# Adding gated expert rows in memory with the scatter, in a one-core transformer block with a mixture of experts

### What is the reference?

```python
# h = layernorm(x) * (1 + cb) + sb ;  xt = h.reshape(-1, D)
logits = xt @ Wr + br
probs, idx = jax.lax.top_k(softmax(logits), 2)
probs = probs / probs.sum(axis=-1, keepdims=True)
h = einsum('td,edf->etf', xt, W1) + b1[:, None, :]
h = layernorm(relu(h), g1, be1)
y = einsum('etf,efd->etd', h, W2) + b2[:, None, :]
y = layernorm(relu(y), g2, be2)
gate = (one_hot(idx, E) * probs[..., None]).sum(axis=1)
ffn = einsum('te,etd->td', gate, y)
x = x + gb * ffn
```

### Which lines change?

The gates of a token are stored behind its row in `hrows` and come with the gather; in the loop VectorE picks the gate of each row's choice (two operations for four tiles) and multiplies it into the row's factor (one small operation per tile). The scatter goes to the output tensor itself and adds: first choices to rows that hold the residual with the shift, second choices to rows of zeros, padding rows to 512 spare rows. A scatter waits for the one four before it. Residual and zeros are written by SyncE's queue around the start of the loop. At the end four transfers from HBM to HBM add the second half to the first. The shift (gate times be2) is computed before the loop, in four products of 128x512. `hrows` is written by plain transfers, with sb added by GpSimd, and no longer by preset and accumulation. The number of weight buffers WS goes from 4 to 6, and some small work (three of eight scalings of W2, the table of experts) goes to GpSimd.

```diff
-WS = 4
+WS = 6
+HW = 2 * D + TOP
+WP = 3
+SHB = (6, 0, 4, 5)
+UG = 4
+SPARE = 4
+CH = 4
+CW = 2048
...
+            for g in range(G):
+                sp.wait_ge(h2_add, g + 1)
+                sp.wait_ge(gates_ok, 1)
+                sp.dma_start(hrows[g * TG * P:(g + 1) * TG * P, 0:D + TOP].rearrange("(t p) d -> p t d", p=P),
+                             H2x[:, g * TG:(g + 1) * TG, :]).then_inc(s_h, 16)
+            def residual_out(g):
+                sp.wait_ge(sh_ok, g + 1)
+                for b in range(g * BG, (g + 1) * BG):
+                    sp.dma_start(out_v[:, b * C:(b + 1) * C, :], x1[:, b * C:(b + 1) * C, :]).then_inc(s_base, 16)
...
-            for u in range(U):
-                sp.wait_ge(s_res[u], 16 * len(range(u, NS, U)))
-            for g in range(G):
-                for k in (1, 0):
-                    sp.dma_start(Y[:, k, g * TG:(g + 1) * TG, :],
-                                 results[k * T + g * TG * P:k * T + (g + 1) * TG * P, :]
-                                 .rearrange("(t p) d -> p t d", p=P)).then_inc(s_y[k][g], 16)
-            for b in range(B):
-                sp.wait_ge(f_out, b + 1)
-                sp.dma_start(out_v[:, b * C:(b + 1) * C, :], xn[:, b * C:(b + 1) * C, :]).then_inc(s_out, 16)
-            sp.wait_ge(s_out, 16 * B)
+            sp.wait_ge(s_last, 16 * CH)
...
             def send(t):
-                gp.indirect_dma_start(results, bass.IndirectOffsetOnAxis(into[:, t:t + 1], 0),
-                                      yo[:, t % U, :], None).then_inc(s_res[t % U], 16)
+                gp.indirect_dma_start(out, bass.IndirectOffsetOnAxis(into[:, t:t + 1], 0),
+                                      yo[:, t % U, :], None, compute_op=ALU.add).then_inc(s_res[t % U], 16)
...
                 gp.wait_ge(l_yb, t + 1)
+                if t >= SPARE:
+                    gp.wait_ge(s_res[(t - SPARE) % U], 16 + (t - SPARE) // U * 16)
                 send(t)
+            for u in range(U):
+                gp.wait_ge(s_res[u], 16 * len(range(u, NS, U)))
+            n = T * D // CW // CH
+            first, second = (out[k * T:(k + 1) * T, :].rearrange("(a r) d -> a (r d)", r=CW // D) for k in range(2))
+            for i in range(CH):
+                gp.dma_start(first[i * n:(i + 1) * n, :], second[i * n:(i + 1) * n, :], accum_op=ALU.add, max_dma_last_dim=4 * CW).then_inc(s_last, 16)
...
+            def slot_gates(t):
+                n = min(UG, NS - t)
+                for i in range(t, t + n):
+                    ve.wait_ge(s_xg[i % UX], i // UX * 16 + 16)
+                me.then(v.tensor_tensor(gs2[:, 0:n, :], XG[:, t % UX:t % UX + n, D:D + TOP], rankmask[:, t:t + n, :], ALU.mult))
+                v.tensor_tensor(num[:, t:t + n], gs2[:, 0:n, 0], gs2[:, 0:n, 1], ALU.add).then_inc(num_ok, 1)
...
+            def gated(t):
+                ve.wait_ge(num_ok, t // UG + 1)
+                ve.wait_ge(l_rstd, t + 2)
+                v.tensor_tensor(rg[:, t % U:t % U + 1], rss[:, (t + 1) % U, 0:1], num[:, t:t + 1], ALU.mult).then_inc(l_gate, 1)
...
-                v.scalar_tensor_tensor(yo[:, t % U, :], yr[:, t % U, :], rss[:, (t + 1) % U, 0:1],
-                                       XG[:, t % UX, D:2 * D], ALU.mult, ALU.mult).then_inc(l_yb, 1)
+                v.scalar_tensor_tensor(yo[:, t % U, :], yr[:, t % U, :], rg[:, t % U:t % U + 1],
+                                       XG[:, t % UX, D + TOP:HW], ALU.mult, ALU.mult).then_inc(l_yb, 1)
...
+            def shift(g):
+                if g == 0:
+                    pe.wait_ge(gt_cp, 1)
+                    pe.wait_ge(be2_ok, C)
+                    pe.wait_ge(h2_ok, G)
+                    pe.wait_ge(rows_ok, 1)
+                mm(ps[:, SHB[g], :], GT[:, :], be2x[:, g * BG:(g + 1) * BG, :, :].rearrange("p b c d -> p (b c d)"),
+                   start=True, stop=True).then_inc(sh_mm, 1)
```

More of the change, by code:

```diff
@@ L63 @@
 K_CTR = K_B + B
-K_N = K_CTR + P
+K_MSK = K_CTR + P
+K_N = K_MSK + NT
 A_C, A_MOD, A_N = 0, B, B + 6 * D
@@ L113, in constants, with build @@
     return c.astype(np.float32)
-def build(nc, x, packa, packb, packl, rowpack, b2, bo, br, W1, W2, g2, be2, const, out, modrows, hrows, results):
+def build(nc, x, packa, packb, packl, rowpack, b2, bo, br, W1, W2, g2, be2, const, out, modrows, hrows):
     ctx = ExitStack()
@@ L136, in build @@
         spare = cst[:, K_SP:K_SP + NS]
+        tilemask = cst[:, K_MSK:K_MSK + NT]
         X = sb("X", [P, NT, D])
@@ L159, in build @@
         g2b = sb("g2b", [P, E, D])
-        be2s = sb("be2s", [E, D])
-        be2g = sb("be2g", [E, B, D])
+        be2t = sb("be2t", [P, D])
+        gw = sb("gw", [P, NT, TOP, E])
         G2 = sb("G2", [P, NT, E])
-        GT = sb("GT", [E, T])
+        GT = sb("GT", [P, P])
         b1x = sb("b1x", [96, P], BF16)
@@ L181, in build @@
         rowt = sb("rowt", [96, 3, 2, D])
-        MB = sb("MB", [P, B, 3, D])
+        MB = sb("MB", [P, B, 4, D])
         st = sb("st", [P, NT, 6])
@@ L192, in build @@
         AD = sb("AD", [P, B, 2, D])
+        be2x = AD[:, :, :, :]
         mx8 = sb("mx8", [P, B, 8])
@@ L207, in build @@
         VT = sb("VT", [P, B, DK])
-        H2 = sb("H2", [P, NT, D])
+        H2x = sb("H2x", [P, NT, D + TOP])
+        H2, gate = H2x[:, :, 0:D], H2x[:, :, D:D + TOP]
         x1T = X[:, :, :]
@@ L226, in build @@
             "p (j n) -> p j n", j=NT * TOP)
-        tw, toki = sb("tw", [P, 3, NS]), sb("toki", [P, NS], U32)
+        tw, toki = sb("tw", [P, 2, NS]), sb("toki", [P, NS], U32)
         token = sb("token", [P, NS], U32)
@@ L230, in build @@
         dm, ed, e1 = (sb(n, [P, NT]) for n in ("dm", "ed", "e1"))
-        gate = sb("gate", [P, TOP, NT])
         Mb = sb("Mb", [P, NT, E], BF16)
@@ L235, in build @@
         cmpl = sb("cmpl", [P, E, E])
-        cmps = sb("cmps", [1, NS, E - 1])
-        etab = sb("etab", [1, NS], I32)
+        rankmask = sb("rankmask", [P, NS, TOP])
+        gs2, num = sb("gs2", [P, UG, TOP]), sb("num", [P, NS])
+        cmps = sb("cmps", [1, E - 1, NS])
+        etabf, etab = sb("etabf", [1, NS]), sb("etab", [1, NS], I32)
+        zero = sb("zero", [P, D])
         reuse = QK[:, :, :, :].rearrange("p b c n -> p (b c n)")
@@ L257, in build @@
         s_pl, s_b2, s_w2, s_g2 = sem("s_pl"), sem("s_b2"), sem("s_w2"), sem("s_g2")
-        s_modw, s_modr = sem("s_modw"), [sem(f"s_modr{n}") for n in range(3)]
+        s_modw, s_modr = sem("s_modw"), [sem(f"s_modr{n}") for n in range(4)]
         s_h, off_ok = sem("s_h"), sem("off_ok")
@@ L286, in build @@
         l_m, l_m2, l_v, l_var, l_aggr, l_std, l_rstd = (sem(n) for n in ("l_m", "l_m2", "l_v", "l_var", "l_aggr", "l_std", "l_rstd"))
-        l_y, l_yrelu, l_yst, l_yg, l_yb = (sem(n) for n in ("l_y", "l_yrelu", "l_yst", "l_yg", "l_yb"))
+        l_y, l_yrelu, l_yst, l_yg, l_yb, l_gate = (sem(n) for n in ("l_y", "l_yrelu", "l_yst", "l_yg", "l_yb", "l_gate"))
         s_res = [sem(f"s_res{u}") for u in range(U)]
-        s_y = [[sem(f"s_y{k}{g}") for g in range(G)] for k in range(TOP)]
-        f_gate, f_sum, f_out, s_out = sem("f_gate"), sem("f_sum"), sem("f_out"), sem("s_out")
-        dm_ok, gt_mm, gt_cp, sh_mm, sh_ok = (sem(n) for n in ("dm_ok", "gt_mm", "gt_cp", "sh_mm", "sh_ok"))
+        dm_ok, gt_mm, gt_cp, sh_mm, sh_ok, num_ok = (sem(n) for n in ("dm_ok", "gt_mm", "gt_cp", "sh_mm", "sh_ok", "num_ok"))
+        be2_ok, h2_add, g2_ok, nt_ok, s_last, s_base = (sem(n) for n in ("be2_ok", "h2_add", "g2_ok", "nt_ok", "s_last", "s_base"))
         class Steps:
@@ L311, in build @@
         x_v = x.rearrange("b (c p) d -> p (b c) d", p=P)
-        out_v = out.rearrange("b (c p) d -> p (b c) d", p=P)
+        out_v = out[0:T, :].rearrange("(t p) d -> p t d", p=P)
         def experts(kind, t):
@@ L344, in _ @@
             sp.wait_ge(s_modw, 16)
-            for n, k in enumerate((0, 1, 3)):
+            for n, k in enumerate((0, 1, 3, 2)):
                 sp.dma_start(MB[:, :, n, :], modrows[:, k, :].rearrange("(a b) d -> a b d", a=1).broadcast_to([P, B, D])).then_inc(s_modr[n], 16)
-            sp.dma_start(hrows.rearrange("(b s) d -> b s d", b=B),
-                         modrows[:, 2:4, :].rearrange("b (a k) d -> b a (k d)", a=1).broadcast_to([B, S, 2 * D])).then_inc(s_pre, 16)
-            sp.dma_start(be2s[:, :], be2).then_inc(s_b2, 16)
+                if n == 1:
+                    sp.dma_start(be2t[:, :], be2).then_inc(s_b2, 16)
+            sp.dma_start(hrows.rearrange("(b s) d -> b s d", b=B)[:, :, D + TOP:HW],
+                         modrows[:, 3:4, :].broadcast_to([B, S, D])).then_inc(s_pre, 16)
             sp.dma_start(g2b[:, :, :].rearrange("p e d -> p (e d)"),
                          g2.rearrange("(a e) d -> a (e d)", a=1).broadcast_to([P, E * D])).then_inc(s_g2, 16)
+            for g in range(G):
[7 more added lines that the diff above has]
+                    sp.dma_start(out_v[:, b * C:(b + 1) * C, :], x1[:, b * C:(b + 1) * C, :]).then_inc(s_base, 16)
+            sp.wait_ge(ready, 4)
```

(169 more changed lines are left out.)

20 lines of the change are left out of this document (11 added, 9 removed).

### Where does the old version spend its time?

One profiled execution on the slowest core, in us unless ns is written; L12 is line 12 of the kernel. 1 busy time (PEld: TensorE's weight loads), 2 busy tenths in 40 slices (PEclk: granted clock), 3 DMA queues, 4 the chain that ended last, 5 costly groups with the idle time before them and its releaser, 6 DMA issues.

```text
span 188.8 us, 4685 instructions
## 1 busy us (share of the span) xinstructions
PE 165.1 (87%) x1246; PEld 146.7 (78%) x1246; DVE 153.5 (81%) x633; ACT 132.9 (70%) x390; POOL 98.1 (52%) x112
## 2 busy tenths in 40 slices
PE   0689999989999988999999999999999999849800
PEld 0367887879986537999999999999999999736700
DVE  0689998969689996599998999899989998962394
ACT  3425565695799993688887888888878888641650
POOL 5024004734073067777877778777777777550000
PEclk9999999999999985999999999999999999985555
DMA  5899388670049238776576766666756661103954
GB/s 180 300 276 290 84 202 246 200 211 10 0 43 153 30 103 287 201 221 204 194 208 183 210 181 211 179 184 179 214 188 181 168 198 55 49 28 118 268 156 139
DMA packets 26690, 31.76 MB, mean 168 GB/s; under 512 B 2601, under 2 KB 18257, under 8 KB 26666
## 3 DMA queue, kind: packets, MB, share of 16 engines
q1 hardware_dynamic: 21434, 22.75, 41.9%
q0 software_dynamic: 5232, 8.72, 18.5%
HBM read 26.79 MB, written 6.77 MB: 178 GB/s over the span
## 4 chain that ended last, share of the span: by engine, by line
PE 73%; DVE 12%; DMA 6%; issue 3%; ACT 2%; POOL 2%; DVEq 1%; SPq 1%; POOLq 0%; ACTq 0%
PE ps L1237 19%; PE ps L1246 17%; PE ps L1231 5%; PE ps L1283 4%; DMA X<-x 4%; PE ps L1226 4%; PE ps L1051 4%; PE ps L1090 3%; PE ps L1122 2%; DVE QK L1014 2%; PE ps L1252 2%; PE ps L1081 2%; PE ps L1074 2%; PE ps L1037 2%; DMA wide<-hrows,token 2%
## 5 line engine op out<-in xcount | busy, mean ns | idle before, releaser
L437 POOL DMA_INDIRECT wide<-hrows,token x39 | 38.1, 976 | 19.9 <-issue 10.4
L440 POOL DMA_INDIRECT results<-AD,into x39 | 39.2, 1006 | 14.7 <-issue 9.2
L1237 PE MATMUL ps<-QK,w1s 128*128 128x128 f32 x312 | 42.8, 282 | 0.0
L1237 PEld LDWEIGHTS ps<-QK,w1s 128*128 128x128 f32 x312 | 41.5, 198 | 1.3 <-issue 0.2
L1246 PE MATMUL ps<-w2x,QK 128*128 x312 | 41.3, 275 | 0.0
L1246 PEld LDWEIGHTS ps<-w2x,QK 128*128 128x128 f32 x312 | 38.0, 191 | 0.0
L595 ACT ACTIVATE QK<-ps 128x512 f32<-128x512 f32 x39 | 23.3, 597 | 10.0 <-PE ps L1237 10.0
L609 ACT ACTIVATE QK<-QK 128x512 f32<-128x512 f32 x39 | 24.5, 628 | 0.0
L940 DVE TENSOR_TENSOR QK<-QK 128x256 f32<-128x256 f32 x39 | 16.4, 419 | 1.8 <-ACT QK L609 1.8
L925 DVE BATCH_NORM_STATS2 yst<-TTx 128x6 f32<-128x128 f32 x39 | 11.5, 294 | 5.0 <-ACT TTx L599 0.9
L1231 PE MATMUL ps<-oneb,b1x 96*128 x39 | 15.4, 394 | 0.0
(11 more groups left out here) (195 smaller groups left out, 331.1 us busy)
## 6 DMA issues: line engine op xcount, KB each, us to landing
w1s<-W SPq DMA_DIRECT2D x39, 256.0 KB
hrows<-modrows SPq DMA_DIRECT2D x1, 2048.0 KB
QK<-results SPq DMA_DIRECT2D x8, 256.0 KB, 5.7
MB<-modrows SPq DMA_DIRECT2D x3, 512.0 KB, 7.3
X<-x SPq DMA_DIRECT2D x4, 256.0 KB, 7.2
hrows<-H POOLq DMA_DIRECT2D x4, 256.0 KB, 5.9
out<-xn SPq DMA_DIRECT2D x8, 128.0 KB, 1.8
cst<-const SPq DMA_DIRECT2D x1, 979.0 KB, 7.2
```

The costliest lines, as they stand in the source:

```text
L437: gp.indirect_dma_start(XG[:, t % UX, :], None, hrows, bass.IndirectOffsetOnAxis(token[:, t:t + 1], 0)).then_inc(s_xg[t % UX], 16)
L440: gp.indirect_dma_start(results, bass.IndirectOffsetOnAxis(into[:, t:t + 1], 0), yo[:, t % U, :], None).then_inc(s_res[t % U], 16)
L1237: ins = mm(ps[:, t % 2, c * P:(c + 1) * P], w1s[:, t % WS, c * P:(c + 1) * P], xT[:, t % 2, :], start=False, stop=c == FC - 1, skip_group_ ...
```

### How long did it take before?

| | |
|---|---|
| median of 3 runs | 191.59 us (190.16 to 191.74) |
| profiled execution: its time, its span | 190.58 us, 188.8 us |
| TensorE busy in the span | 165.1 us (87%) |
| VectorE | 153.5 us (81%) |
| ScalarE | 132.9 us (70%) |
| GpSimd | 98.1 us (52%) |
| mean granted clock of TensorE | 0.927 |
| DMA traffic | 31.76 MB, 168 GB/s |

### Did it help?

The kernel now needs 11.8% more time.

The changed kernel takes 212.69 us (median of 4 runs, 212.3 to 214.59) against 190.88 us before (4 runs). The ratio is 1.118, 95% interval 1.110 to 1.127: it is slower by 21.8 us. Two further runs of the changed kernel, outside this median, took 213.42 and 215.17 us. The profiled execution took 214.59 us, the longest of its four, with a span of 212.5 us; that of before had 188.8 us.

A forecast was written before the change was run, and what follows sets the result against it. The prediction took TensorE to pace the expert loop and a serial chain to bound the tail; -6 (tail) + 1.2 (VectorE) + 0.3 (stage before the loop) = -4.5, say 187.1 us, forecast 187.0 us, range 183.0 to 191.0 us.

The forecast's parts named there:

- the price of the adding scatter: Tail: the last accumulating scatter lands in 3.8 us instead of 2.8 us because it reads the target first, about 173.2.
- a way to a slower kernel: Expert loop: VectorE or GpSimd becomes the pace, 0.2 us per tile, 8 us, giving 194 us; slower by over 1%: 0.14.
- TensorE sets the pace of the loop: Expert loop: TensorE is busy 19.77 us in a stretch of 20 us, and one tile takes about 2.29 us.
- The VectorE work in the loop: Expert loop: small added operations, some 0.2 us per tile against 0.19 us free; charged 0.03 us on 39 tiles, 1.2 us.
- The tail: Behind the loop: read-backs, gate work, shift work and output transfers give way to four accumulating transfers, giving back about 6 us.
- The closing: End of the kernel, after the last accumulating transfer lands near 182.4: half a microsecond.
- The stage ahead of the loop: Before the loop: four shift products and four additions, most beside other work, charged 0.3 us.

The follow-up runs named there:

- run 14: Not a run or kernel: the words come from "Gathers run 14 tiles ahead", where "run" is a verb; no follow-up run has this label.

### Why was the prediction wrong?

**The main cause.** GpSimd sets the end of the changed kernel, because every adding scatter takes 1.59 us of its time where a plain one took 1.00 us. With the scatter made plain and nothing else changed, the kernel took 201.0 us instead of 212.7 us; with the adding scatter put alone into the kernel before (with zeros in the target and a wait for the scatter four before, which held up one scatter for 0.3 us), it took 209.3 us instead of 192.4 us measured beside it. A tile needs one gather (0.99 us), one scatter (1.59 us) and twice 0.30 us between them, 3.19 us from one gather to the next, while the expert loop needed 2.29 us. Gathers run 14 tiles ahead, so TensorE is not starved at once; the debt piles up in the scatters. In the profiled execution VectorE started to write the last tile at 186.5, and its scatter, the last one, started at 195.2.

**The step that failed: the price of the adding scatter.** The prediction charged it as a landing, 3.8 us instead of 2.8 us, once at the end. That size was near (3.3 us for the last one), but the cost that counts is GpSimd's time per instruction, 39 times 0.6 us = 23 us. That GpSimd had little room could be read from the profile before: 16 of its instructions in 20 us are one every 1.25 us (0.96 us busy and the 0.30 us up to the next), two per tile are 2.5 us, more than the 2.29 us of a tile. It caught up only in the last 14 tiles, which have no gather, where it waited 4.7 us for VectorE, 4.1 us of them ahead of the last four scatters. Only such waits could take up part of the 23 us. The prediction saw these 1.25 us and named GpSimd as a way to a slower kernel, with 194 us, but priced it at 0.2 us per tile, a third of the 0.6 us that each scatter takes longer.

**That TensorE sets the pace of the loop** held for the kernel before and for the changed kernel with a plain scatter and without the gate work: 176 matrix instructions in 20 us and 192.1 us in all, level with the kernel before. It did not hold for the changed kernel, with 160 in 20 us. The gate work by itself brings that loss, since with a plain scatter and the gate work there are 159; but GpSimd's stream was longer than the loop in any case. The same 20 us in these two variants, with plain scatters, first without the gate work and then with it (busy time and instructions of TensorE's matrix and weight parts, VectorE, ScalarE and GpSimd, granted clock, DMA share, GB/s):

```profile
120.00:140.00 20.00, 20.00 (x176) 19.64 (x176) 18.57 (x80) 17.00 (x54) 15.43 (x16) 1.00 0.68 188
```

```profile
120.00:140.00 20.00, 19.48 (x159) 18.43 (x158) 18.57 (x83) 14.81 (x49) 15.20 (x16) 1.00 0.65 183
```

**The VectorE work in the loop** was charged with 0.03 us per tile, since 0.19 us looked free. The price was 8.9 us, 0.23 us per tile, measured with plain scatters (201.0 us with the gate work, 192.1 us without). The free time was not where the work was put: the small product (0.15 us) stands in front of the operation that ScalarE waits for, and VectorE waits for ScalarE's answer, so the tile grew from 2.29 to 2.44 us; the rest is about what the gate choice adds once in four tiles (2.72 us for such a tile). Beside adding scatters this work costs nothing: without it the changed kernel took 213.5 us.

**The tail** was to give back about 6 us and gave 2.15 us: from the start of the last scatter to the end it took 17.3 us against 19.45 us in the kernel before. Up to the end of the traffic the sum was near: 13.0 us forecast, and the last bytes moved at about 208 us, 12.8 us after the last scatter began. The closing was mis-sized: 0.5 us charged, 4.5 us without traffic measured. Here are the last windows of the changed kernel (columns as above):

```profile
207.00:208.00 1.00, 0.00 (x0) 0.00 (x0) 0.00 (x0) 0.00 (x0) 0.00 (x0) 0.50 0.08 16
208.00:209.00 1.00, 0.00 (x0) 0.00 (x0) 0.00 (x0) 0.00 (x0) 0.00 (x0) 0.50 0.00 0
```

In the kernel before only the last 0.8 us are without traffic. The trace shows what the end waits for. SyncE's wait for the four transfers ends at 208.9 us, and at the end of the program it then waits 3.4 us more; the first two lines are the changed kernel's, the third the kernel before's:

```profile
SPq L127 <- DMA out<-out: 47.1, 1, 47.1
SPq L127 <- PEq L127: 3.4, 1, 3.4
```

```profile
SPq L118 <- PEq L118: 0.2, 1, 0.2
```

The view puts this wait down to TensorE's queue, but TensorE had closed at 182.5 us. The last of the engines to close is GpSimd: its DRAIN, the instruction with which an engine closes, ends at 212.3 us, 3.4 us after SyncE's wait for the transfers. GpSimd has such a DRAIN in the kernel before too; there it ended at 177.1 us, while SyncE still read results back, and cost nothing. The wait is 3.4 us in all three variants of the changed kernel, and 0.2 us in the kernel before with the adding scatter, whose last transfers are SyncE's: so it belongs to ending with GpSimd's transfers and not to the adding scatter. What GpSimd does in the DRAIN no run shows.

Against the kernel before with the adding scatter alone, whose tail took 17.5 us, the new tail gained 0.2 us. There the shift products of TensorE were over before the last scatter; in the kernel before, VectorE's last addition of the shift ran until 179.3 us and its final sums began behind it.

**The stage ahead of the loop**, with four shift products on TensorE and four additions on GpSimd, was charged with 0.3 us, since most of them were to run beside other work. The first gather starts 5.3 us later in the profiled execution and 4.2 to 5.5 us later in the three variants of the changed kernel. That they cost nothing beside other work was what failed here: the four additions take GpSimd 4.8 us, and VectorE operations beside them take about four times as long. The clearest case is the variant with a plain scatter and without the gate work, since VectorE is level with the kernel before up to 52.8 us there and the granted clock is 1.00 in both until 55 us. First the kernel before, then this variant:

```profile
53.03 0.29 DVE L830 SCALAR_TENSOR_TENSOR score<-eq,sc 128x128 f32<-128x128 f32 x1
...
54.58 0.29 DVE L834 TENSOR_TENSOR Mb<-score,best 128x128 bf16<-128x128 f32 x1
```

```profile
52.51 4.77 POOL L475 TENSOR_TENSOR H2x<-H2x,MB 128x512 f32<-128x512 f32 x4 [4.00 <-ACT H2x L594]
...
53.96 1.16 DVE L888 SCALAR_TENSOR_TENSOR score<-eq,sc 128x128 f32<-128x128 f32 x1
...
56.37 1.07 DVE L892 TENSOR_TENSOR Mb<-score,best 128x128 bf16<-128x128 f32 x1
```

With a third such operation, 1.16 us instead of 0.29 us, this moves the products on TensorE that place the rows from 54.9 to 57.5 us. Behind them, in the changed kernel, the product for the tile counts took 0.61 us instead of 0.23 us and the product of choice and place 0.76 us instead of 0.42 us, again beside GpSimd's share. The Trainium skill, page "GPSIMD Engine Reference", section "Specifications", says that GpSimd shares its SBUF interfaces with VectorE, with contention for VectorE instructions in a 2-port perf mode or with two SBUF inputs. All five operations named here have two such inputs, and the traces agree. An operation with one tensor input grew as well beside an addition, from 0.20 us to 1.16 us in the changed kernel (the denominator of the gates, off the path in that execution), so two inputs are not the only case; which of the two conditions it met no run shows. Last, the table of tokens takes 8.5 us from the place rows to the tokens instead of 7.45 us (10.05 us in the variant above), with four shift products of 1.1 us on TensorE in and before it.

In the profiled execution of the changed kernel the placing products are 3.3 us late (58.2 us) by another way: the granted clock was 0.50 (1.2 GHz) between 50 and 55 us, where it was 1.00 (2.4 GHz) before, though TensorE had been busy from 45 to 50 us in both and stayed so, and VectorE had the choice ready at 55.8 us. So there the clock carries the larger part of the 5.3 us. It is no cause of the late start in general: with plain scatter and without the gate work it was 1.00 in that stretch, and the first gather started no earlier (72.24). How much each contribution is worth by itself was not measured.

### What carries over to other kernels?

Price an operation on the engine that issues it as well as by its landing: in these runs an indirect transfer of 128 rows cost GpSimd about 1 us, and a scatter of 128 rows of 512 B with addition 1.6 us. Before work is moved to the scatter, add up the issuer's instructions per tile and compare the sum with the tile's time; a lead in the gathers hides an overrun until the end. Free time of an engine in a software pipeline is free only at the place where it waits: work put ahead of an operation that another engine waits for lengthens the tile. Elementwise work moved to GpSimd is not free either: VectorE operations beside it took 0.3 to 0.9 us longer here. And a program that ends with GpSimd's own transfers ended 3.4 us after they were complete.

### What did the runs show of the hardware?

The adding scatter leaves in many more packets. The software queue carried 7680 packets with adding scatters and 3312 with plain ones, in the same kernel and with the same 8.76 MB: 4368 more, 112 for each of 39 scatters. The kernel before shows the same step when its scatter adds, from 5232 to 9600. The sizes tell what they are. Here are the pages' lines, first the changed kernel and then it with a plain scatter; each count holds the smaller sizes too:

```profile
DMA packets 30787, 31.63 MB, mean 149 GB/s; under 512 B 2593, under 2 KB 22849, under 8 KB 30634
```

```profile
DMA packets 26419, 31.63 MB, mean 159 GB/s; under 512 B 2593, under 2 KB 17857, under 8 KB 26266
q0 software_dynamic: 3312, 8.76, 17.6%
```

With addition there are 4992 = 39 x 128 packets more of 512 B to 2 KB and 624 = 39 x 16 fewer of 2 to 8 KB: each of the 128 rows of 512 B goes as a packet of its own, where the plain scatter sends 16 packets of 4096 B.

The Trainium skill, page "DMA: Bandwidth & Descriptors", section "SWDGE vs HWDGE vs iDMA", says that GpSimd writes the descriptors of its transfers in software, in packets of preferably at most 4096 B; the trace agrees for the plain scatter, with its 4096 B. The same section ties accumulation during a DMA to GpSimd, and no run here tried another engine. That the extra 0.6 us is the writing of the extra packets is likely and was not shown by itself.

The price does not come from company: between 187 and 197 us no other engine computes, and the scatters still take 1.55 us each.
